# State sums by accumulating transfers, and expert outputs added by GpSimd and transposed once a pass

## The diff under test

The first product of each odd total (state 1) is written by VectorE straight into y_odd. Thirteen of the other products of a mixer pass are added by transfers that GpSimd issues and that accumulate in memory, even states into u (which holds D * xb) and odd states into y_odd. The products of the last two states are added by GpSimd's tensor_tensor, and a step `join` adds the two totals. u gets two buffers, and the rings of b and c have six places in place of eight. In the expert block the scaled output of expert 0 is written into y_sum, GpSimd adds the other seven to it one by one, and TensorE transposes y_sum once a pass. The lists of steps of all engines are new.

```
-        NRING, NINJ, NREAD = 8, 3, 3
+        NRING, NINJ, NREAD = 6, 3, 3
...
+        def summed(i):
+            m, at = i // (S - 1), i % (S - 1)
+            return S * m + at + (at > 0)
+        EVENS, ODDS = (S - 2) // 2, (S - 4) // 2
+        def added(n):
+            m, s_ = n // S, n % S
+            if s_ >= S - 2:
+                return m_sum, 2 * m + s_ - (S - 3)
+            if s_ % 2 == 0:
+                return m_even, 16 * (EVENS * m + s_ // 2 + 1)
+            return m_odd, 16 * (ODDS * m + (s_ - 1) // 2)
...
+                if st == "add":                                   # GpSimd
+                    g, e = n // (E - 1), n % (E - 1) + 1
+                    pool.wait_ge(f_scaled, E * g + e + 1)
+                    if e > 1:
+                        pool.wait_ge(f_added, n)
+                    nc.gpsimd.tensor_tensor(y_sum[:, :], y_sum[:, :], y_part[:, e % 2, :], ALU.add).then_inc(f_added, 1)
...
                 if st == "sum":                                   # GpSimd
+                    n = summed(n)
+                    m, s_ = n // S, n % S
+                    total = u[:, m % 2, :, :] if s_ % 2 == 0 else y_odd[:, :, :]
                     pool.wait_ge(m_read[0], n + 1)
                     pool.wait_ge(m_read[1], n + 1)
...
+                    if s_ == 0:
+                        pool.wait_ge(m_skip, m + 1)
+                    elif s_ != 3:
+                        pool.wait_ge(*added(n - 2))
+                    if s_ < S - 2:
+                        nc.gpsimd.dma_start(total.rearrange("p h t -> p (h t)"),
+                                            read[:, n % NREAD].rearrange("p h t -> p (h t)"), accum_op=ALU.add)\
+                            .then_inc(added(n)[0], 16)
                     else:
-                        pool.wait_ge(m_sum, n)
-                    before = u if n % S == 0 else y_ssm
-                    nc.gpsimd.tensor_tensor(y_ssm[:, :, :], before[:, :, :], read[:, n % NREAD, :, :], ALU.add).then_inc(m_sum, 1)
+                        nc.gpsimd.tensor_tensor(total, total, read[:, n % NREAD, :, :], ALU.add).then_inc(m_sum, 1)
+                if st == "join":
+                    pool.wait_ge(m_sum, 2 * n + 2)
+                    nc.gpsimd.tensor_tensor(u[:, n % 2], u[:, n % 2], y_odd[:, :, :], ALU.add).then_inc(m_join, 1)
...
                 if st == "tr":                                    # TensorE
-                    e = n % E
-                    pe.wait_ge(f_scaled, n + 1)
...
+                    pe.wait_ge(f_added, (E - 1) * (n + 1))
...
                     for t in range(TT):
-                        cols = slice(t * P, (t + 1) * P)
-                        mm = nc.tensor.matmul(yt_ps[:, cols], y_part[:, n % 2, cols], ident[:, :], is_transpose=True,
-                                              start=(e == 0 and t == 0), stop=(e == E - 1), skip_group_check=True)
+                        mm = nc.tensor.transpose(yt_ps[:, t * P:(t + 1) * P], y_sum[:, t * P:(t + 1) * P], ident[:, :])
...
                 if st == "scale":                                 # VectorE
-                    if n >= 2:
-                        dve.wait_ge(f_acc, n - 1)
+                    if e == 0 and n > 0:
+                        dve.wait_ge(f_back, n // E)
+                    if e >= 3:
+                        dve.wait_ge(f_added, (E - 1) * (n // E) + e - 2)
+                    dst = y_part[:, e % 2, :] if e > 0 else y_sum[:, :]
...
                 if st in ("read0", "read1"):                      # VectorE
-                    if n >= NREAD:
-                        dve.wait_ge(m_sum, n - NREAD + 1)
+                    before = n - NREAD if (n - NREAD) % S != 1 else n - 2 * NREAD
+                    if n % S == 1 and n > S:
+                        dve.wait_ge(m_join, n // S)
+                    elif n % S != 1 and before >= 0:
+                        dve.wait_ge(*added(before))
...
+                    product = y_odd[:, h, :] if n % S == 1 else read[:, n % NREAD, h, :]
```

More of the change, by code:

```diff
@@ L79, in macaron_kernel @@
         y_part = sb("y_part", [P, 2, T])
+        y_sum = sb("y_sum", [P, T])
         m_stat = sb("m_stat", [P, TT, 6])
@@ L87, in macaron_kernel @@
         zg = sb("zg", [P, 2, NH, T])
-        u = sb("u", [P, NH, T])
+        u = sb("u", [P, 2, NH, T])
         conv = sb("conv", [P, NH, T])
@@ L99, in macaron_kernel @@
         read = sb("read", [P, NREAD, NH, T])
-        y_ssm = sb("y_ssm", [P, NH, T])
+        y_odd = sb("y_odd", [P, NH, T])
         dt_lin, dt_abs = conv, conv_th
         m_norm = conv[:, :, :].rearrange("p h (q d) -> p (h q) d", d=D)
-        w1_stage = [b_bc[:, e, 0:H] for e in range(E)]
-        in_stage = c_bc[:, 0, 0:2 * DI]
+        w1_stage = [b_bc[:, e, 0:H] if e < NRING else c_bc[:, e - NRING, 0:H] for e in range(E)]
+        in_stage = c_bc[:, E - NRING, 0:2 * DI]
         mask_dram = nc.dram_tensor("mask_dram", (3, E, T), f32).ap()
@@ L138, in macaron_kernel @@
         f_up, f_relu, f_down = sem("f_up"), sem("f_relu"), sem("f_down")
-        f_scaled, f_acc, f_epi = sem("f_scaled"), sem("f_acc"), sem("f_epi")
+        f_scaled, f_added, f_back, f_epi = sem("f_scaled"), sem("f_added"), sem("f_back"), sem("f_epi")
         m_ln, m_pow, m_normed = sem("m_ln"), sem("m_pow"), sem("m_normed")
@@ L150, in macaron_kernel @@
         m_inject, m_sum = sem("m_inject"), sem("m_sum")
+        m_even, m_odd, m_join = sem("m_even"), sem("m_odd"), sem("m_join")
         m_decay, m_scan, m_read = ([sem(f"{name}{h}") for h in range(NH)] for name in ("m_decay", "m_scan", "m_read"))
@@ L162, in macaron_kernel @@
             sp=dict(a="mask_out", b="mask_in", c="bc_out", d="b_in", e="c_in", f="store"),
-            pool=dict(a="norm", b="mnorm", c="inject", d="sum", e="gather"),
+            pool=dict(a="norm", b="mnorm", c="inject", g="add", d="sum", e="gather", f="join"),
             act=dict(a="w1_high", b="xcopy", c="vec", d="gexp", e="maskT", f="relu", g="mixer_weights", h="m_xhi", i="evac",
@@ L172, in macaron_kernel @@
             sp="""
-                abbbbabbbcdbdddeeeedeadbbbbeddeceeeddadddeebbedddcebbeeedabedbbdeebeeddddcdddedabeeebbbdddeeeddabeee
-                bbbafbbbffbf""",
+                abbbbabcbbbddeeadbddebbeedeedcddbeeeaddbbbedbededdeeedcddeeabdbebbddeeddeceddeeabeddbebbddeeddedaebe
+                bbbabbfffbbf""",
             pool="""
-                aaabaccccdcdcdcdcdcdcdbdcdcccddcdcdcdcddcecdcdadcbdccddcddccdcdcdcccdddcdcdcebdcddacdccccdddcdcdcdcc
-                dcdcddcdcdceccdadcdcdddcccdcdcddccddcdcdddea""",
+                aagggaggggbagcgccdccggdccggcdgcddbccdddcdggcdccdcgddgccddfecggdgccdacdbcddcgcgddgccdccgdddggcccddcgc
@@ L178, in macaron_kernel @@
+                ddfdecbccdcgdcdacgddcccddgccgddcgcddcggdccddfcedcggdccdcgdadccdgcdggcddcgcddccgdcdgddfeggagggggggggg""",
             act="""
[L179 to L182, removed]
@@ L183, in macaron_kernel @@
-                ffrdffsrffseffrfsfrfrsfffrfsffsrfffsfrfsfsffrffsrfffffffffbffffdffefffffffffffffffffffffffffff""",
+                abcfaafafdafafefffffffbffffdffafffffagfffeffffffffffbfffhffijijiikkffllmdfnnooffppfffsferfqffsrfffsr
+                ffsffrsffrfffsrffrsfbffffsfrfhsrffijrisjiffifkklldsfmrffsnrsnorffsfoppffrfsfrfffsrfferfsfrfsfsfrqffr
+                sffffrsffbfsrfffshfrsffrfrffsfrsfifjrisdrjifffsrfikeklfflmsfrnffsnoopprfsffrqfsffrsfffsrfsrfffrhfsri
+                fjsijffrsfifsifbrskkllrmffsdrnffsrnffrfoofsrppfsfrfsfferfsffrfsffrsffrfsfqffrsffrsffsfrfsffrffsrffsr
@@ L184, in macaron_kernel @@
+                ffbfsrfsfffdrsffefrsfrfffsrffsffrsfffrfrfsffrsffffffffffffbfffffdeffffffffffffffffffffffffffff""",
             pe="""
[L185 to L188, removed]
+                baeceeeedeeeeeeaeeeeceeeeedeeeeeeeeeeeeaeeeefeeeegehhehhceiejjeedeeeeeeeaeeeeeeeeeeeeeeefeeeeegeeehe
@@ L189, in macaron_kernel @@
+                hehheceieejjeeeeeeeeeeedeeeeeeekeefeeeeeaeeegeeeeeceeheeehheeheeedeiejeejeeeeeefeeeeeekeegeehhheeehe
+                aeecijeejeeeeedeeeeeeeeefeeeeeeeeeeekeeeeeeeeeeaeeeceeedeeeeeeefeeeeeeeeeeeeeeeeeekeeeeaeeeeceedfeee
+                eeeeeeeeeeeeeeeeeeeeeeeeeef""",
             dve="""
-                bcaadeaaaaffbffcafdaebfffhgcifjkkkkkkdebflmfpqnopqfnonopfqnopqnofpqpnofqnopqnofpgiqcfnopqjpqnfpqodkk
-                kkkknpqofnopqnofnopqnolemnofpnqfpoqnopqpqnfpfqrogbinonpocqfnopqjpnfodkekkkqkpqnpqfokpqfnopqnopqfnonp
@@ L192, in macaron_kernel @@
-                oqnopqnofpqlpmnqffonopqginpoqfpqnorpqnojfbpkqkkkknofkpcqndofpnoqnopqepnqopnoqffnopqnopqnpqfopqfnopnq
-                opqnogflmnofpqpqnofpnqopqnorbnfopqcfnpqfopnodeqnofpqnopfqnopnoqngfpqofnopqpnqopqfpqfnopqnopqnofrbffc
-                dfegffffffffg""")
+                bacadeaabfacaffdebffaaffhfgicfjkkkkkkdefblmfnpoqfpqfnopqnopqnffopqnopfnoqgniopqcfpnqojpnoqfkkkkkkpno
+                dqfpqnopqnopqnpfqoflmnoepnqfopnoqfnopqnpqopfnqrobgfpnqoipnfqocpnqofpqnjopfnoqdnopqnpoqfnopnqkokekkkk
@@ L197, in steps @@
```

(61 more changed lines are left out.)

## The computation

```
x = x + 0.5 * ffn(layernorm(x))
x = x + mixer(layernorm(x))
x = x + 0.5 * ffn(layernorm(x))

ffn(x):   gate = x @ W_gate                      # 8 experts, the best 2 kept
          mask = softmax(gate where gate >= second largest, else -inf)
          h = relu(x @ W1[e] + b1[e])            # 128 -> 512, for every expert e
          y = h @ W2[e] + b2[e]                  # 512 -> 128
          return mean over e of y * mask[e]
mixer(x): xb, z = split(x @ in_proj)             # 256 channels each
          xb = silu(conv4(xb))
          dt = softplus(xb @ x_proj[dt] @ dt_proj + dt_bias)
          b, c = xb @ x_proj[b], xb @ x_proj[c]  # 16 states
          state[s] = exp(-exp(A_log[:, s]) * dt) * state[s] + dt * b[s] * xb
          y = sum over s of state[s] * c[s]
          return ((y + D * xb) * silu(z)) @ out_proj
```

## The kernel as it stood

| | |
|---|---|
| median of 3 executions | 535.91 us (535.8 to 536.24) |
| the profiled execution: its time, its span | 535.86 us, 534.1 us |
| TensorE matmuls, busy | 493.8 us (92%) |
| VectorE, busy | 372.4 us (70%) |
| GpSimd, busy | 346.9 us (65%) |
| ScalarE, busy | 337.0 us (63%) |
| data moved, mean rate | 57.98 MB, 109 GB/s |

### Its profile

How to read it: one execution, slowest core, us unless ns; L and a number is a source line. 1 busy time by engine, 2 the same in 40 slices (tenths; PEclk the granted TensorE clock), 3 DMA queues, 4 the chain that set the end, 5 groups by cost and what they waited for, 6 DMA issues and landing times.

```text
span 534.1 us, 6160 instructions
## 1 busy us (share of the span) xinstructions
PE 493.8 (92%) x1825; PEld 302.0 (57%) x1825; DVE 372.4 (70%) x626; ACT 337.0 (63%) x532; POOL 346.9 (65%) x198
## 2 busy tenths in 40 slices
PE   2999999999999998798979969799999999999997
PEld 2666665656564556464545644365656556666664
DVE  2321344498999889898798999999899989432111
ACT  2645449975689973768885685679666666344432
POOL 2020220499987799969989998997998999620000
PEclk9999999999999999998999998999999999999999
DMA  8820030942513245114318142138141430007000
GB/s 240 250 104 1 1 120 5 349 164 80 153 45 115 89 134 223 39 41 140 140 35 322 40 139 103 39 132 303 39 158 39 172 146 0 1 0 202 17 0 21
DMA packets 25598, 57.98 MB, mean 109 GB/s; under 512 B 3302, under 2 KB 11932, under 8 KB 25564
## 3 DMA queue, kind: packets, MB, share of 16 engines
q1 hardware_dynamic: 25564, 57.58, 31.4%
HBM read 56.13 MB, written 1.44 MB: 108 GB/s over the span
## 4 chain that ended last, share of the span: by engine, by line
PE 43%; DVE 26%; issue 14%; ACT 9%; POOL 7%; DVEq 0%; POOLq 0%; ACTq 0%
PE ye_ps L511 19%; PE z_ps L500 16%; DVE d_ps L683 12%; DVE read L692 4%; POOL y_ssm L349 4%; ACT d_ps L450 3%; PE yt_ps L520 2%; ACT hid L389 2%; DVE y_part L648 2%; DVE conv L666 2%; POOL inject L338 2%; PE side_ps L548 1%; PE side_ps L479 1%; DVE xres L593 1%; POOL zg L353 1%
## 5 line engine op out<-in xcount | busy, mean ns | idle before, releaser
L511 PE MATMUL ye_ps<-hid,w 128*128 128x512 f32 x512 | 261.9, 593 | 3.8 <-DVE y_part L648 3.0
L389 ACT ACTIVATE hid<-z_ps,vec_cols 128x512 f32<-128x512 f32 x256 | 170.2, 682 | 92.1 <-PE z_ps L500 91.3
L500 PE MATMUL z_ps<-f_xhi,w_hi 128*128 128x512 f32 x256 | 172.4, 673 | 10.1 <-ACT hid L389 9.9
L338 POOL TENSOR_TENSOR inject<-dtu,b_bc 128x1024 f32<-128x1024 f32 x64 | 152.7, 2395 | 22.9 <-DVE dtu L678 13.4
L683 DVE TENSOR_TENSOR_SCAN d_ps<-d_ps,inject 128x512 f32<-128x512 f32 x128 | 154.8, 1221 | 17.8 <-ACT d_ps L450 15.5
L349 POOL TENSOR_TENSOR y_ssm<-y_ssm,read 128x1024 f32<-128x1024 f32 x60 | 144.1, 2402 | 11.0 <-DVE read L692 8.6
L450 ACT ACTIVATE d_ps<-xpad,a_neg 128x512 f32<-128x512 f32 x128 | 87.6, 690 | 63.5 <-DVE read L692 63.0
L511 PEld LDWEIGHTS ye_ps<-hid,w 128*128 128x128 f32 x512 | 96.3, 189 | 27.8 <-ACT hid L389 3.5
L500 PE MATMUL z_ps<-f_xlo,w_hi 128*128 128x512 f32 x256 | 101.7, 397 | 0.0
L500 PE MATMUL z_ps<-f_xhi,w_lo 128*128 128x512 f32 x256 | 101.2, 395 | 0.0
L648 DVE SCALAR_TENSOR_TENSOR y_part<-ye_ps,vec_cols,mask_bc 128x512 f32<-128x512 f32 x64 | 47.4, 743 | 76.1 <-PE yt_ps L520 36.7
(11 more groups left out here) (95 smaller groups left out, 307.2 us busy)
## 6 DMA issues: line engine op xcount, KB each, us to landing
mask_bc<-mask_dram SPq DMA_DIRECT2D x32, 512.0 KB, 6.0
b_bc<-bc_dram SPq DMA_DIRECT2D x32, 512.0 KB, 5.3
c_bc<-bc_dram SPq DMA_DIRECT2D x32, 512.0 KB, 5.9
b_bc<-in_L_ffn_W_dram SPq DMA_DIRECT2D x8, 256.0 KB, 6.0
w<-in_L_ffn_W_dram SPq DMA_DIRECT2D x4, 512.0 KB, 6.8
xres<-in_L_attn_x_dram SPq DMA_DIRECT2D x4, 256.0 KB, 5.4
out_dram<-xres SPq DMA_DIRECT2D x4, 256.0 KB, 4.7
c_bc<-in_L_attn_in_proj_w_dram SPq DMA_DIRECT2D x1, 256.0 KB
```

The costliest lines, as they stand in the source:

```text
L338: nc.gpsimd.tensor_tensor(inject[:, n % NINJ, :, :], dtu[:, m % 2, :, :], bcast, ALU.mult).then_inc(m_inject, 1)
L389: nc.scalar.activation(hid[:, n % NHB, :], z_ps[n % 2][:, :], ACT.Relu, bias=vec_cols[:, i:i + 1]).then_inc(f_relu, 1)
L500: mm = nc.tensor.matmul(z_ps[n % 2][:, :], w[:, i // HT, cols], v[:, g % 2, :], start=(k == 0), stop=(k == 2))
L511: nc.tensor.matmul(ye_ps[e % 2][:, :], w2[:, e % E, ht, :], hid[:, v % NHB, :], start=(ht == 0), stop=(ht == HT - 1)).then_inc(f_down, 1)
```

## On the chip

New time over old: 1.0146, so slower.

The changed kernel took 546.16 us (543.88 to 547.36, four executions), the kernel before beside it 536.08 us: the medians are 10.1 us apart. The measured ratio is 1.0146, with a 95% interval of 1.010 to 1.0193, so the change costs 5 to 10 us, where a gain of 23 us had been forecast. The profiled execution took 547.36 us, with a span of 545.2 us, 11.1 us more than before.

What follows compares the result with a forecast made beforehand. VectorE was to become the limit of the mixer's stretch. The terms summed as 536 - 15 (stretch) - 6 (start) - 3 (last pass) = 512 us; the prediction was 513 us, 8 in 10 between 499 and 535.

Steps and rivals of the forecast that it cites:

- VectorE loses nothing: its scans, reads and expert scalings stay.: In the mixer's stretch, VectorE was to keep all its work, 321.4 us, and become the limit there.
- VectorE is then idle 5% of the time: In the mixer's stretch, VectorE's work with 5% idle gives 321.4 / 0.95 = 338 us, 15 less.
- The transfers need not set the pace.: Accumulating transfers in the mixer have 11 us, two states of 5.5 us; a plain 512 KB transfer lands in 5.3 to 5.9.
- The gains at the start and in the last pass, 6 and 3 us: The start, about one and a half passes, gains 6 us; the last pass 4 less 1.2 for its last addition, 3.
- GpSimd's sum: GpSimd loses 125 us of sums, gains 42 us of additions in the mixer's stretch and 52 issues; about 30 us better off.
- the break-even: GpSimd comes out even if each of 52 issues costs (125 - 42) / 52 = 1.6 us; about 1 us was expected.
- The slower way that the prediction priced: Each issue holds GpSimd 2.5 us: 370 us of work there, 388 with idle, kernel about 562 us; slower overall: 0.17.

## Afterwards

### Why the prediction was wrong

**The main cause.** The change made VectorE, which sets the pace of the mixer's stretch, busier, though it gave VectorE no work. Small VectorE steps of the normalisation and the routing, 0.17 to 0.19 us when unhindered, wait while GpSimd works. Such waits grew from 19.0 to 32.4 us; VectorE's busy time between the first and the last scan rose from 321.4 to 329.7 us, its idle time stayed at 30 us, and the stretch rose from 351.9 to 359.9 us, 8.0 of the 11.1 us by which the two profiled executions differ. With these steps replaced by fills in both kernels, the changed one took 523.4 us and the one before 529.8, beside 539.4 for the kernel before as it is (ratios 0.9713, interval 0.9659 to 0.9767, and 0.9836, interval 0.9796 to 0.9876): the loss of 1.5% became a lead of 1.3%. It is not the only cost: with each accumulating transfer cut to an eighth of its bytes, and the waits nearly as they were (30.7 us), the changed kernel took 539.6 us beside 539.4, 1.4% less than with the whole transfers. Of the two, the waits cost more (2.7%, from the loss to the lead).

**"VectorE loses nothing: its scans, reads and expert scalings stay."** This step failed. Those groups did stay (the scans took 154.8 us before and 153.7 after); the prediction left out the small steps, and VectorE's busy time in the stretch rose by 8.3 us. The trace of the kernel before had a sign of it: a variance step of 128x4 elements with a mean of 818 ns, next to one of the same shape with 161. The forecast missed by 33 us. Some 22 of them lie in this stretch (338 us forecast, 359.9 measured): 8 in VectorE's busy time, and 13 in its idle time, a step judged below; the rest lies at the start and behind the last scan.

**Why the waits got longer while GpSimd had less to do.** GpSimd's work in the stretch fell from 321.8 to 284.1 us. But behind an issued transfer its records overlap by about 0.3 us, often over several instructions, where 0.08 us was the most before. A VectorE step that comes upon them can wait for two or three of them and not one. With the 52 transfers replaced by tiny fills the overlaps were gone, no wait was over 2.2 us, the waits summed to 19.7 us, and the kernel took 525.4 us beside 538.3 for the kernel before. With the transfers kept and the 56 additions left out, waits up to 5.2 us remained, but there were six in place of 13, in sum 18.0 us, and the kernel took 527.3 us. Both halves of the change take part.

The Trainium skill, page "SBUF — State Buffer", section "Who interferes with whom", says that a VectorE instruction with two inputs in SBUF contends with a GpSimd instruction that reads SBUF, and that the later one blocks until the other has finished. The trace agrees in kind: mask, with two inputs in SBUF, ended 0.05 us after GpSimd's inject, and the scans, whose first input is in PSUM, stayed at 1.22 us. In length it goes further: the waits here spanned up to three GpSimd instructions. And two inputs are not what all these steps share: the variance step, with one, waited up to 3.6 us.

**"VectorE is then idle 5% of the time": 15 us less.** This step failed too: the idle time was to fall to 17 us and stayed at 30. It had no row behind it. Between the first and the last scan VectorE hardly waited for the engines that the change relieves. Its waits in the kernel before (who waited for whom: us in total, times, longest):

```profile
DVE d_ps L683 <- ACT d_ps L450: 15.5, 27, 1.7
DVE d_ps L683 <- POOL inject L338: 2.1, 2, 1.8
...
DVE y_part L648 <- PE yt_ps L520: 0.5, 1, 0.5
DVE read L692 <- POOL y_ssm L349: 0.5, 1, 0.5
DVE y_part L648 <- PE ye_ps L511: 0.4, 1, 0.4
```

Only 2.6 us of it stood behind GpSimd and 0.9 behind TensorE. Even with the small steps replaced in both kernels, the change gains only about 6 us.

**"The transfers need not set the pace."** Half right. The prediction allowed 11 us for a transfer; they landed in 5.6 to 6.8 us in the median and none took longer than 10.8. But they filled, with the loads, 0.76 of the transfer engines' time in the stretch in place of 0.33, and the chain of work that ended last, followed back through the stretch, runs through them for 8% of it. Its five longest pieces (start, us, what):

```profile
165.07 10.38 DMA u<-read
182.54 3.98 issue
335.36 5.24 issue
376.44 10.27 DMA y_odd<-read
410.11 8.80 DMA y_odd<-read
```

The two called "issue", in which no releaser is seen, lie where VectorE's mask (from 182.32 us, 4.27 us long) and gshift (from 335.32 us, 5.35) stood behind GpSimd: these waits are on the chain too.

With the transfers cut to an eighth, the kernel came down by 1.4%, and VectorE's idle time between the scans from 30.2 to 22.9 us: the idle time that the change did free was lost there.

**The gains at the start and in the last pass, 6 and 3 us.** The mechanism was right, the sizes were not kept. With 224 idle transposes put back, the scans began 2.5 us later and the last pass took 3.8 us longer than in the changed kernel. Against the kernel before, however, the scans began 1.0 us later and the last pass was only 0.9 us shorter. The additions on GpSimd explain 1.2 us of the last pass, which took 63.1 us without them in place of 64.2. For the start they explain little (106.2 us without them, 106.5 with), and without the transfers, none of which comes before the first scan, the scans began at 105.1 us, so a difference of 1 us says little there. What the new lists of steps cost was not tried.

**GpSimd's sum.** It held: an issue took 0.97 us, the break-even was 1.6, and GpSimd was 38 us better off in the stretch. It was not the engine that counted. The slower way that the prediction priced, 562 us with issues of 2.5 us, did not come about. (Its 388 us, for 370 us of work with 5% idle, should be 389; nothing hangs on that.)

### What to carry to other kernels

Before taking work off an engine, look at what the busiest engine waits for. Here it filled 91% of its time and hardly stood behind the relieved engines, so there was little to gain: some 7 us of its idle time at best. Busy time is not work: compare the mean of a small step with its shortest record, and where one is several times the other, see which GpSimd instruction ends with it. Transfers issued from GpSimd cost twice here: 50.6 us of GpSimd, which had room, and 11.4 us of VectorE, which had not (its busy time in the stretch with the transfers cut to an eighth, 327.9 us, against none at all, 316.5). Replaced by fills, which read nothing, the small steps no longer waited. Moving them away from the issues, or giving them an input from PSUM, was not tried.

### What the runs showed of the hardware

GpSimd's records overlap by about 0.3 us behind an issued transfer, and the overlap lasts over nearly all of the instructions that follow without a pause (78 overlaps of over 0.2 us in the changed kernel, most of them under 0.4); without transfers none is over 0.09 us. Why an issue does this is not shown by any run.

TensorE gave back most of what it had been spared. 224 transposes of 0.145 us went, 32 us, yet its busy time fell only from 493.8 to 487.9 us. The granted clock of the scans' stretch fell from 0.99 to 0.93 of 2.4 GHz, so more of the stretch ran at 1.2 GHz; TensorE was idle there for 42 us and not 26, and the mean of one large group of matmuls (z_ps from f_xhi and w_hi) rose from 673 to 733 ns. With the idle transposes put back the clock was 0.96, and the kernel was slower all the same, 556.1 us beside 539.4 for the kernel before.
